# A shared expert in halves, eight output buffers and sixteen blocks a loop turn in a fused recurrence and mixture-of-experts kernel

**Profiler page.** The page is one execution under the profiler, slowest core; times in us unless marked ns, Lnnn a source line. Parts: engine busy times, 40 slices in busy tenths (PEclk is TensorE's granted clock), DMA queues, the critical chain, the costliest instruction groups (busy, mean ns, idle before and its releaser), DMA issues.

```text
span 476.1 us, 8446 instructions
## 1 busy us (share of the span) xinstructions
PE 387.1 (81%) x1725; PEld 288.8 (61%) x1726; DVE 295.7 (62%) x992; ACT 221.5 (47%) x579; POOL 228.9 (48%) x242
## 2 busy tenths in 40 slices
PE   3869697929768728888889999999999999999950
PEld 2635354826645513544468888888887787788720
DVE  4768679999889292221135555555565776677785
ACT  2778958677762320000034554545454444455410
POOL 2000002816777777773015555665554655555550
PEclk9888786875956756899899999999999999999995
DMA  8970000212349994333225565655589679779805
GB/s 256 403 270 2 0 1 25 100 41 84 110 158 386 441 379 166 124 138 110 69 66 177 178 180 166 194 174 174 174 282 315 213 237 305 240 212 327 283 23 176
DMA packets 41841, 87.60 MB, mean 184 GB/s; under 512 B 7204, under 2 KB 32295, under 8 KB 41296
## 3 DMA queue, kind: packets, MB, share of 16 engines
q1 hardware_dynamic: 28528, 54.90, 34.7%
q0 software_dynamic: 10704, 30.07, 18.0%
q10 hardware_dynamic: 2576, 2.27, 1.5%
HBM read 49.81 MB, written 39.71 MB: 188 GB/s over the span
## 4 chain that ended last, share of the span: by engine, by line
PE 44%; DVE 20%; DMA 12%; issue 9%; ACT 8%; POOL 6%; DVEq 1%; SPq 0%; POOLq 0%; ACTq 0%
PE PS L1182 12%; DMA choice_rows<-block_out_s,block_meta 9%; PE PS L1196 6%; PE PS L1145 6%; POOL choice_rows L435 6%; PE PS L1095 4%; PE PS L1152 4%; PE PS L1175 3%; PE PS L1050 3%; DMA resid<-in_x 2%; PE PS L1189 2%; DVE st L663 2%; DVE resid L992 1%; ACT payload_and_xn_t L549 1%; ACT L599 1%
## 5 line engine op out<-in xcount | busy, mean ns | idle before, releaser
L435 POOL DMA_INDIRECT choice_rows<-block_out_s,block_meta x127 | 126.0, 992 | 117.4 <-issue 61.2
L421 POOL DMA_INDIRECT bucket_rows<-payload_and_xn_t,dest x96 | 100.2, 1044 | 115.8 <-DVE dest L855 87.1
L1182 PE MATMUL PS<-expert_weights,block_rows_t 128*128 x508 | 130.8, 380 | 0.0
L1182 PEld LDWEIGHTS PS<-expert_weights,block_rows_t 128*128 128x128 f32 x508 | 86.9, 191 | 6.7 <-issue 0.3
L1196 PE MATMUL PS<-expert_weights,block_hidden_t 128*128 x254 | 77.0, 385 | 0.0
L619 ACT ACTIVATE block_rows_t<-PS 128x256 f32<-128x256 f32 x127 | 48.7, 383 | 49.8 <-PE PS L1175 49.7
L609 ACT ACTIVATE block_silu_s<-PS 128x128 f32<-128x128 f32 x127 | 35.2, 277 | 62.1 <-PE PS L1182 62.1
L962 DVE SCALAR_TENSOR_TENSOR block_hidden_s<-block_silu_s,block_meta,PS 128x128 f32<-128x128 f32 x127 | 43.9, 346 | 29.3 <-ACT block_silu_s L609 27.4
L968 DVE COPY block_out_s<-PS 128x256 f32<-128x256 f32 x127 | 53.3, 419 | 11.7 <-DMA choice_rows<-block_out_s,block_meta 10.1
L956 DVE COPY block_meta<-block_rows_s 128x2 f32 x127 | 23.2, 183 | 44.1 <-issue 43.7
L1175 PE MATMUL PS<-ident,block_rows_s 128*128 128x128 f32 x254 | 48.6, 273 | 1.4 <-DVE resid L945 1.3
(11 more groups left out here) (177 smaller groups left out, 514.4 us busy)
## 6 DMA issues: line engine op xcount, KB each, us to landing
block_rows_s<-bucket_rows SPq DMA_DIRECT2D x127, 160.0 KB, 2.4
payload_and_xn_t<-choice_rows SPq DMA_DIRECT2D x16, 768.0 KB, 6.4
bucket_rows<-pad_rows SPq DMA_DIRECT2D x1, 5120.0 KB, 27.1
expert_weights<-in_experts SPq DMA_DIRECT2D x1, 4224.0 KB, 13.9
expert_weights<-in_experts SPq DMA_DIRECT2D x1, 3456.0 KB, 15.9
expert_weights<-in_experts SPq DMA_DIRECT2D x1, 2688.0 KB, 18.2
resid<-in_x SPq DMA_DIRECT2D x4, 512.0 KB, 8.9
choice_rows<-block_out_s,block_meta POOLq DMA_INDIRECT x127
```

The costliest lines, as they stand in the source:

```text
L421: nc.gpsimd.indirect_dma_start(out=bucket_ap[:, :], out_offset=bass.IndirectOffsetOnAxis(ap=dest[:, t, k:k + 1], axis=0), in_=PAY[:, t, :] ...
L435: nc.gpsimd.indirect_dma_start(out=choice_ap[0:rows, :], out_offset=bass.IndirectOffsetOnAxis(ap=meta_id[:, slot, 1:2], axis=0), in_=yy[:, ...
L1182: ins = mm(PS[:, 2 + r, 0:2 * P], xT[:, r, k * P:(k + 1) * P], W[:, bass.ds(w + k * 2 * P, 2 * P)], start=(k == 0), stop=(k == KD - 1))
```

**Starting point.**

| what | value |
|---|---|
| time, median of 3 runs | 477.52 us (476.13 to 478.02) |
| the profiled execution: time, span | 477.82 us, 476.1 us |
| busy over the span: TensorE, its weight loads, DVE, ScalarE, GpSimd | 387.1, 288.8, 295.7, 221.5, 228.9 us |
| first and last matmul of the blocks | from 241.09 to 459.78 us |
| granted TensorE clock, 170 to 190, 190 to 200, 240 to 460, 460 to 476 us | 0.58, 0.83, 1.00, 0.60 |
| DVE's additions of the last two token tiles | from 468.55 to 473.91 us |
| GpSimd busy, 200 to 210, 210 to 220, 220 to 240 us | 7.56, 7.42, 0.00 us |

**Task.**

```python
def _silu(x): return jax.nn.silu(x)
...
x = x + _L0_attn_ref(_layernorm(x), ...)      # projection, gates, complex linear scan, output projection
x = x + _L0_ffn_ref(_layernorm(x), ...)
...
def _L0_ffn_ref(x, gate_w, w11, w33, w22, sw1, sw2, sw3):
    xf = x.reshape(-1, DIM)
    w, idx = _gate(xf, gate_w)                # 4 of 8 groups, then 6 of 32 experts; weights normalised, times 2.5
    c = jnp.zeros((T, E), xf.dtype).at[jnp.arange(T)[:, None], idx].add(w)
    g = jnp.einsum('td,eid->tei', xf, w11)    # 256 -> 128 per expert
    u = jnp.einsum('td,eid->tei', xf, w33)
    act = jax.nn.silu(g) * u
    y = jnp.einsum('tei,te,edi->td', act, c, w22)
    shared = jax.nn.silu(xf @ sw1.T) * (xf @ sw3.T) @ sw2.T    # 256 -> 256 -> 256
    return (y + shared).reshape(x.shape)
```

**Patch.**

- The shared expert is computed in halves of 128 hidden channels, each with its own two PSUM banks and its own Silu and product. Its hidden values have two buffers, the second over the input and output projection's weights, so that the next sequence's gate and up matmuls are issued between the halves' products and the down matmuls of the sequence before.
- The first sequence's two halves are issued before `positions(4)` and `positions(5)`. DVE does `choose(5)` ahead of `places(4)`, with the chunks' members kept apart.
- Output buffers go from 4 to 8, block metadata from 8 to 16 slots, and a loop turn from 8 to 16 blocks (16 to 64 rolled).
- TensorE's expert offsets are kept in four registers over loop turns instead of being loaded again at a turn's start.
- The last token tile but one (number 14) is summed by TensorE with identity matmuls in PSUM, copied and stored by ScalarE.

```diff
@@ -38,7 +38,9 @@
     EW = KD * 2 * P + D
     NXS = 8
     UNSEL, PICKED = -4.0, 9.0
-    NY = 4
+    NY = 8
+    NMETA = 16
+    LP = 16
     SKIP = 1 << 20
     MAGIC = 1.5 * 2.0 ** 23
     TWO_PI = 6.283185
@@ -50,6 +52,7 @@
     V5 = PH * E
     UNROLL_AT = 64
     RING = 6
+    PE_SUM = NT - 2
     LOAD_AT = {0: 70, 1: 73, 2: 76, 3: 79, 4: 94, 5: 97, 6: 100, 7: 103, 8: 117, 9: 119, 10: 121, 11: 123}
     ADD_AT = {0: 66, 1: 72, 2: 78, 3: 84, 4: 90, 5: 96, 6: 102, 7: 108, 8: 113, 9: 117, 10: 121, 11: 125}
     ADD_RATE = {n: 1 if n < 8 else 2 for n in range(NT)}
@@ -106,8 +109,9 @@
         XN2T = ROWS[:, NT * ROW:].rearrange("p (b k n) -> p b k n", b=B, k=KD)
         RINGS = ROWS[:, 0:RING * TOPK * D].rearrange("p (s k d) -> p s k d", s=RING, k=TOPK)
         PADT = sb("pad_rows", [P, ROW])
-        w_in_s = sb("w_in_s", [P, KD, D])
-        w_out_s = sb("w_out_s", [P, KD, D])
+        IN_OUT = sb("w_in_and_w_out", [P, 2 * KD * D])
+        w_in_s = IN_OUT[:, 0:KD * D].rearrange("p (k n) -> p k n", k=KD)
+        w_out_s = IN_OUT[:, KD * D:].rearrange("p (k n) -> p k n", k=KD)
         w_out_n = sb("w_out_n", [P, D])
         bd = sb("gate_blockdiag", [P, 2, KD, P])
         sw13_s = sb("sw13_s", [P, KD, 2, D])
@@ -159,12 +163,14 @@
         hh = sb("block_hidden_s", [P, 2, P])
         hT = sb("block_hidden_t", [P, 2, P])
         yy = sb("block_out_s", [P, NY, D])
-        meta = sb("block_meta", [P, NXS, 2])
+        meta = sb("block_meta", [P, NMETA, 2])
         meta_id = meta[:, :, :].bitcast(i32)
         PAY_id = PAY.bitcast(i32)
-        SHG = AB
+        SHG = [AB[:], IN_OUT[:]]
+        GATE_BANK, UP_BANK = (4, 0), (5, 1)
         after_loop = xs[:, :, :].rearrange("p s r -> p (s r)")
         PROD = [after_loop[:, n * SEQ:(n + 1) * SEQ] for n in range(4)]
+        SUMMED = after_loop[:, 0:D]
         scratch = [0]
 
         def table_scratch(n):
...
@@ -360,12 +368,12 @@
                     sp.wait_ge(s_fin, n - RING + 1)
                 sp.dma_start(RINGS[:, n % RING].rearrange("p k d -> p (k d)"), choice_t[NT - 1 - n]).then_inc(s_cin[n], 16)
 
-            for j in range(NXS):
-                load_block(j, j, None)
-            with sp.Fori(NXS, UNROLL_AT, NXS) as i:
-                for u in range(NXS):
-
-                    load_block(i + u, u, i + (u - NXS + 1))
+            for j in range(LP):
+                load_block(j, j % NXS, j - NXS + 1 if j >= NXS else None)
+            with sp.Fori(LP, UNROLL_AT, LP) as i:
+                for u in range(LP):
+
+                    load_block(i + u, u % NXS, i + (u - NXS + 1))
             for j in range(UNROLL_AT, BLOCKS):
                 load_block(j, j % NXS, j - NXS + 1)
                 for n in range(NT):
@@ -375,10 +383,10 @@
                 if n not in LOAD_AT:
                     load_choices(n)
             for n in range(NT):
-                if n not in LOAD_AT:
-                    sp.wait_ge(s_fin, n + 1)
+                if n not in LOAD_AT and n != PE_SUM:
+                    sp.wait_ge(s_fin, n + 1 if n < PE_SUM else n)
                     sp.dma_start(out_d[n], resid[:, n, :]).then_inc(s_out, 16)
-            sp.wait_ge(s_out, 16 * (NT - len(LOAD_AT)))
+            sp.wait_ge(s_out, 16 * (NT - len(LOAD_AT) - 1))
 
 
         @block.gpsimd
@@ -438,13 +446,13 @@
                     bounds_check=last_row, oob_is_err=False).then_inc(s_ys[slot % NY], 16)
 
             pool.reg_mov(end_row, rows_open(0) - 1)
-            with pool.Fori(0, FIRST_BOUND, NXS) as i:
-                for u in range(NXS):
+            with pool.Fori(0, FIRST_BOUND // LP * LP, LP) as i:
+                for u in range(LP):
                     scatter(i + u, u, i + u + 1, rows_open(0))
-            for j in range(FIRST_BOUND, BLOCKS):
+            for j in range(FIRST_BOUND // LP * LP, BLOCKS):
                 if rows_open(j) != rows_open(j - 1):
                     pool.reg_mov(end_row, rows_open(j) - 1)
-                scatter(j, j % NXS, j + 1, rows_open(j))
+                scatter(j, j % LP, j + 1, rows_open(j))
 
 
         @block.scalar
...
@@ -598,10 +606,12 @@
                     (ln2_transposed, 5), (scores, 5)):
                 stage(i)
 
-            def shared(b):
-                act.wait_ge(s_shgp, b + 1)
-                at_least(act, s_shyp, b)
-                A(SHG[:].rearrange("p (h n) -> p h n", h=KD), PS[:, 2:4, :], ACT.Silu).then_inc(s_shs, 1)
+            def shared_silu(b, h):
+                act.wait_ge(s_shgp, 2 * b + h + 1)
+                at_least(act, s_shyp, b - 1)
+                if h == 0 and b == 1:
+                    act.wait_ge(s_outp, NCH)
+                A(SHG[b % 2][:, h * SEQ:(h + 1) * SEQ], PS[:, GATE_BANK[h], :], ACT.Silu).then_inc(s_shs, 1)
 
             def silu(j, r):
 
...
@@ -647,7 +658,11 @@
                     stored += 1
             for n in range(stored, len(LOAD_AT)):
                 store(n)
-            act.wait_ge(s_out_act, 16 * len(LOAD_AT))
+            act.wait_ge(s_sump, 1)
+            A(SUMMED, PS[:, 0, 0:D], ACT.Copy).then_inc(s_fin_act, 1)
+            act.wait_ge(s_fin_act, 1)
+            act.dma_start(out_d[PE_SUM], SUMMED).then_inc(s_out_act, 16)
+            act.wait_ge(s_out_act, 16 * (len(LOAD_AT) + 1))
 
 
         @block.vector
...
@@ -893,7 +908,7 @@
                     (places, 2), (gate_pair, 4), (z_sum, 4), (turns, 5), (ln2_stats, 3), (gate_input, 4), (z_parts, 5),
                     (ln2_shift, 3), (rotate_back, 4), (z_sum, 5), (scan_rotate, 4), (gate_pair, 5), (gate_input, 5),
                     (rotate_back, 5), (choose, 3), (ln2_stats, 4), (places, 3), (ln2_shift, 4), (scan_rotate, 5),
-                    (ln2_stats, 5), (ln2_shift, 5), (choose, 4), (places, 4), (choose, 5), (places, 5)):
+                    (ln2_stats, 5), (ln2_shift, 5), (choose, 4), (choose, 5), (places, 4), (places, 5)):
                 stage(i)
 
 
@@ -933,27 +948,32 @@
             TSC(tabf[:, 4:5], tabf[:, 2:3], float(EW), None, M).then_inc(s_tabf, 1)
             TSC(tabf[:, 5:6], tabf[:, 2:3], 2.0, float(D), M, AD).then_inc(s_tabf, 1)
             dve.wait_ge(s_tabp, 1)
-            V.tensor_copy(tabs[0:1, 0:3 * P], PS[0:1, 0, 0:3 * P]).then_inc(s_tab, 1)
-
-            def shared_hidden(b):
-                dve.wait_ge(s_shs, b + 1)
-                TT(SHG[:].rearrange("p (h n) -> p h n", h=KD), SHG[:].rearrange("p (h n) -> p h n", h=KD),
-                   PS[:, 4:6, :], M).then_inc(s_shh, 1)
+            V.tensor_copy(tabs[0:1, 0:3 * P], PS[0:1, 3, 0:3 * P]).then_inc(s_tab, 1)
+
+            def shared_hidden(b, h):
+                dve.wait_ge(s_shs, 2 * b + h + 1)
+                part = SHG[b % 2][:, h * SEQ:(h + 1) * SEQ]
+                TT(part, part, PS[:, UP_BANK[h], :], M).then_inc(s_shh, 1)
 
             def shared_out(b):
                 dve.wait_ge(s_shyp, b + 1)
                 TT(resid[:, tiles(b), :], resid[:, tiles(b), :],
                    PS[:, 6:8, :].rearrange("p a (c d) -> p (a c) d", d=D), AD).then_inc(s_resid, 1)
 
+            shared_hidden(0, 0)
+            shared_hidden(0, 1)
             for b in range(B):
-                shared_hidden(b)
+                if b + 1 < B:
+                    shared_hidden(b + 1, 0)
                 shared_out(b)
+                if b + 1 < B:
+                    shared_hidden(b + 1, 1)
 
             def take_meta(j, slot, loads):
 
-                dve.wait_ge(s_xs[slot], loads)
+                dve.wait_ge(s_xs[slot % NXS], loads)
                 col = dve.value_load(tabs[0:1, bass.ds(j + 2 * P, 1)], min_val=D, max_val=D + 2 * (E - 1))
-                V.tensor_copy(meta[:, slot, :], xs[:, slot, bass.ds(col, 2)]).then_inc(s_meta, 1)
+                V.tensor_copy(meta[:, slot, :], xs[:, slot % NXS, bass.ds(col, 2)]).then_inc(s_meta, 1)
 
             def hidden(j, r, slot):
 
...
@@ -1007,8 +1027,10 @@
                     if n in ADD_AT and ADD_AT[n] <= s < ADD_AT[n] + TOPK // ADD_RATE[n]:
                         for _ in range(ADD_RATE[n]):
                             add_choice(*divmod(adds["done"], TOPK))
-            while adds["done"] < NT * TOPK:
+            while adds["done"] < PE_SUM * TOPK:
                 add_choice(*divmod(adds["done"], TOPK))
+            for k in range(TOPK):
+                add_choice(NT - 1, k)
 
 
         @block.tensor
...
@@ -1128,45 +1151,63 @@
                     (project, 5), (out_project, 2), (ln2_transpose, 2), (positions, 1), (logits, 2), (residual_in, 3),
                     (gate, 5), (positions, 2), (out_project, 3), (residual_in, 4), (ln2_transpose, 3), (logits, 3),
                     (out_project, 4), (positions, 3), (residual_in, 5), (out_project, 5), (ln2_transpose, 4),
-                    (logits, 4), (ln2_transpose, 5), (logits, 5), (positions, 4), (positions, 5)):
+                    (logits, 4), (ln2_transpose, 5), (logits, 5)):
                 stage(i)
-            pe.wait_ge(s_tabf, 3)
```

(158 more changed lines are left out.)

1 line of the change is left out of this document (removed).

**Predicted.** The prediction took the serial shared expert up to 241.09 us, then TensorE at 1.63 us a block, as bounds; 477.5 - 15.5 (start) - 5 (buffers) - 1.2 (turns, registers) gave about 456 us, range 450 to 462 us.

**Outcome.** New time over old: 0.9576, so faster.

The changed kernel takes 456.24 us (median of 10 runs, 453.53 to 458.21) beside 477.12 us of the kernel before on the same chips: a ratio of 0.9576, 95% interval 0.9546 to 0.9606, or 20.9 us less. The profiled execution took 453.96 us, with a span of 451.8 us.

A forecast was written before the change was run, and what follows sets the result against it.

The forecast's parts named there:

- the earlier start: Start of the blocks: first block near 225.5 us instead of 241.1, 15.5 us less.
- the shorter blocks: Blocks' run on TensorE: 5 us less for the output buffers and 1.2 us for fewer turns and kept registers.
- The idle time between a sequence's matmuls is hidden: Shared expert on TensorE: pipelining hides nearly all of the 9.5 us idle between gate and up and down matmuls.
- One sequence's gate and up matmuls, about 8 us, leave the path, so that the shared expert ends near 222 us: Shared expert: one sequence's gate and up matmuls, about 8 us, go ahead of the last positions; end near 222 us.
- Rows, held up by GpSimd's scatters, set the start at 225.5 us: Before the blocks: scatters end near 219.6 us; with landing about 2.5 and row load 2.4 us, start near 225.5 us.
- Eight buffers save 5 us of waits: Blocks' output buffers: four cover 6.5 us against a scatter's 6.58, eight cover 13 us; 5 us counted.
- Fewer turns and kept registers save 1.2 us: Loop turns of the blocks: fewer turns and expert registers kept over them, 1.2 us counted.
- TensorE's sum at the end gains nothing: Kernel's end: DVE's 5.36 us of additions halved, but TensorE's seven-term sum takes some 6 us at half speed; nothing counted.

**Why the prediction held, and which of its steps did not.**

The forecast was 456 us, from 450 to 462, and the measured median is 456.24 us. That it came so close is in part luck: of the earlier start 15.5 us were forecast and 12.5 measured, of the shorter blocks 6.2 and 9.7, and the two errors offset each other. (The start is counted from the end of the last routing scores, which ScalarE computes, since the stages ahead of them differ by some 3 us between executions of the same code.) The main cause of the 20.9 us is the shared expert's interleaving by halves, which lets the blocks begin about 12 us earlier: with the early start taken out and the interleaving left, the first block came 58.9 us after the last routing scores, against 70.7 us before the change and 58.2 us in the changed kernel. The second cause is the output buffers: with four put back, the blocks took 215.8 us instead of 209.0, and the kernel 462.6 us. With a turn put back to eight blocks as well, the blocks took 216.2 us; the 2.5 us between that and the 218.7 us of the kernel before are for the most part the kept registers', since pauses at loop turns, 2.1 us in the kernel before, were gone there.

- **The idle time between a sequence's matmuls is hidden.** This held: 9.5 us before the down matmuls became 1.4 us. The forecast named no term for what came with it: these matmuls went from 18.1 to 14.5 us, for the most part because the first and last sequence's had a granted clock of 0.69 and 0.70 before and 1.00 after.
- **One sequence's gate and up matmuls, about 8 us, leave the path, so that the shared expert ends near 222 us.** This failed. The two terms named, 9.5 and 8 us, taken off 241.09 us give 223.6 rather than 222 us, and the kernel gave neither. The early matmuls took 8.87 us on TensorE ahead of the last two counts of positions, and the table of blocks, which needs these, was copied 17.4 us after the last scores instead of 12.3. The first products then waited behind the table in DVE's order, while TensorE stood idle for 6.17 and 1.23 us; its granted clock was 0.56 from 180 to 190 us, and the next eight matmuls took 6.12 us instead of 3.45. The shared expert ended at 226.5 us. Moving the first products ahead of the table, and with them the next eight matmuls, made it end at 220.68 us, so the 222 us could be had, but in another order than the change's.
- **Rows, held up by GpSimd's scatters, set the start at 225.5 us.** A block's rows are loaded only after all scatters into the table have landed. That this is a floor was right, but it did not set the start, and that the number came near was luck. In the changed kernel the shared expert's last addition released the first block, at 226.57 us. The scatters ended at 220.06 us and the first load was issued at 222.63 us, so the rows were ready near 224.9 us, an estimate with the 2.3 us from issue to first transpose of the run with the products ahead of the table. The forecast's own terms, 219.6, 2.5 and 2.4 us, add up to 224.5 and not to 225.5 us. In that other run TensorE did wait for the rows, 6.38 us, and started at 225.81 us, 0.76 us earlier; its scatters had ended at 220.92 us. The 15.5 us forecast for the start were 14.5 us between the two profiled executions, and 12.5 us by the distance from the scores.
- **Eight buffers save 5 us of waits.** The mechanism held and the term was too small: 6.8 us by the run with four buffers. The scatters that a copy waited for took 5.84 to 6.58 us, beside loads of choices (768 KB each), and to that come DVE's copy and the issue, 7.5 us in all for a buffer's turn that had 6.5. Where only block rows were loaded, from 250 to 325 us of the changed kernel, those whose landing the profile tells took 2.5 to 3.2 us, and the last scatter of all, with neither beside it, 2.10 us. The Trainium skill ("DMA: Bandwidth & Descriptors", section "Anatomy of one DMA — SWDGE (gpsimd) path") puts one GpSimd-issued DMA at about 2.0 us and its bytes over 436 GB/s; for 128 KB that is an estimate of 2.3 us. The lone scatter agrees, with 2.10 us, and those beside block rows nearly do, with a median of 2.6 us; those that a copy waited for beside loads of choices, about three times as long as the lone one, do not.
- **Fewer turns and kept registers save 1.2 us.** Too small again, and only one of the two does it: with four buffers, eight blocks a turn and kept registers the pauses at six turns, 2.1 us in the kernel before, were gone. Longer turns by themselves moved the blocks by 0.4 us.
- **TensorE's sum at the end gains nothing.** This held, 16.2 us against 16.3 us from the blocks' last matmul to the end, though the sum was quicker than thought: 4.6 us for seven terms, not 6. DVE's additions for the last tile, which began at 446.40 us when its load had landed, ended at 449.13 us, and TensorE's sum at 449.22. That the kernel would have ended later without it was not tried.

**What to carry to other kernels.**

Before a serial stage is interleaved, look for the second end that its successor waits for: here the rows were ready some 16.5 us before the shared expert let the kernel before begin its blocks (its first load was issued at 222.13 us and takes some 2.3 us, against a start at 241.09 us), and that caps what any further work on the stage can bring. Work that is moved forward into an idle stretch of an engine delays what stands behind it in that engine's program; here that fed the table of blocks, which came 17.4 us after the last scores with the move and 13.0 us without it, and the move brought 0.8 us at most. A ring of buffers is to be sized by the landing time under the traffic of its own stage, not by that of a transfer alone.

**What the runs showed that was not expected.**

A loop turn of eight blocks costs TensorE nothing that the profile shows when no register is loaded at its start; with such loads it paused up to 0.5 us at each of six turns. And a start that comes earlier but after a long wait is not all gain. With the shared expert's first products moved ahead of the table of blocks, TensorE waited 6.4 us for rows, and its granted clock fell meanwhile: it was 1.00 from 219.4 to 222 us, 0.81 from 222 to 224 us and 0.50 from 224 to 230 us. From 226 to 232 us it was 0.66, against 1.00 in the changed kernel, and the blocks took 1.9 us more. A long wait is not the only way to such a beginning: with the early start taken out, the clock was 0.73 from 232 to 238 us and the blocks took 1.7 us more, though TensorE had waited just 1.41 and 1.31 us, as long as in the changed kernel, which kept 1.00. Why the clock fell there stays open. The stretches from 226 to 232 us follow (stretch, length, busy time of TensorE, weight loads, DVE, ScalarE and GpSimd with counts, granted clock, DMA share, GB/s). With the products ahead of the table:

```profile
226.00:232.00 6.00, 5.61 (x23) 4.35 (x23) 1.16 (x5) 2.15 (x7) 0.00 (x0) 0.66 0.51 153
```

The changed kernel:

```profile
226.00:232.00 6.00, 5.28 (x29) 4.23 (x29) 2.31 (x8) 2.78 (x10) 0.00 (x0) 1.00 0.55 148
```
